# The attention phase of a two-layer block: the same instructions, another order of issue on each engine

**Profiler page.** How to read it: one execution, slowest core, us unless ns; L and a number is a source line. 1 busy time by engine, 2 the same in 40 slices (tenths; PEclk the granted TensorE clock), 3 DMA queues, 4 the chain that set the end, 5 groups by cost and what they waited for, 6 DMA issues and landing times. The chain is left out here.

```text
span 1763.3 us, 31677 instructions; the slowest of 8 cores (1750.9 to 1763.3 us)
## 1 busy us (share of the span) xinstructions
PE 1550.0 (88%) x10042; PEld 1197.6 (68%) x10042; DVE 1234.0 (70%) x3532; ACT 956.3 (54%) x2471; POOL 802.1 (45%) x1672
## 2 busy tenths in 40 slices
PE   6799999999999999999999959999558888876776
PEld 5588888888888888888888734444236666653565
DVE  4367777777777666767675458999747767753997
ACT  3355555555555565655555548898514554443442
POOL 3556465656565655556564336676431211110121
PEclk9899999999999999999999969999769999997898
DMA  5344343433232323232331136222200201001000
GB/s 146 76 122 132 101 121 96 108 84 99 83 99 80 103 79 105 76 106 76 94 89 49 42 117 194 84 78 67 67 28 7 55 7 55 13 7 39 21 28 30
DMA packets 222101, 135.01 MB, mean 77 GB/s; under 512 B 76104, under 2 KB 220656, under 8 KB 221936
## 3 DMA queue, kind: packets, MB, share of 16 engines
q1 hardware_dynamic: 220272, 132.14, 26.9%
q10 hardware_dynamic: 1664, 0.86, 0.2%
HBM read 92.58 MB, written 40.37 MB: 75 GB/s over the span
## 5 line engine op out<-in xcount | busy, mean ns | idle before, releaser
L1007 PE MATMUL a_f<-a_xT,a_Wqgv 128*128 128x256 f32 x768 | 179.3, 383 | 0.1
L449 POOL TENSOR_TENSOR a_rstd<-a_mv,a_lneps 128x4 f32<-128x4 f32 x96 | 19.2, 200 | 312.2 <-DVE a_mv L750 311.4
L1007 PEld LDWEIGHTS a_f<-a_xT,a_Wqgv 128*128 128x128 f32 x768 | 141.3, 191 | 23.1 <-issue 6.3
L742 DVE BATCH_NORM_STATS2 a_stats<-a_x 128x6 f32<-128x256 f32 x384 | 134.1, 411 | 9.0 <-DMA a_x<-in_x 9.0
L488 POOL TENSOR_TENSOR a_Xb<-a_Xb,a_outer 32x14 f32<-32x14 f32 (+6 forms) x448 | 114.2, 255 | 35.1
L484 POOL TENSOR_TENSOR a_outer<-a_Xb,a_Gb 32x14 f32<-32x14 f32 (+6 forms) x448 | 112.3, 251 | 35.3
L1450 PE MATMUL b_g<-b_xT,k_wg 128*128 128x512 bf16 (+1 forms) x384 | 115.8, 383 | 13.4 <-DVE b_h L1410 12.6
L1410 DVE SCALAR_TENSOR_TENSOR b_h<-b_u,b_su,b_si 128x512 f32<-128x512 f32 (+1 forms) x128 | 92.8, 740 | 33.7 <-ACT b_si L1363 29.5
L1397 DVE TENSOR_REDUCE b_parts<-b_h 128x1 f32<-128x1024 f32 x96 | 115.6, 1206 | 0.0
L1450 PE MATMUL b_u<-b_xT,k_wu 128*128 128x512 bf16 (+1 forms) x384 | 115.1, 381 | 0.0
L1325 POOL TENSOR_TENSOR b_h<-b_upp,b_sip 128x512 f32<-128x512 f32 x64 | 81.3, 1270 | 68.8 <-PE b_t L1429 38.7
(11 more groups left out here) (354 smaller groups left out, 4339.4 us busy)
## 6 DMA issues: line engine op xcount, KB each, us to landing
a_x<-in_x SPq DMA_DIRECT2D x64, 256.0 KB, 4.0
a_xT<-in_xT SPq DMA_DIRECT2D x64, 256.0 KB, 4.7
xn_scratch<-a_xno SPq DMA_DIRECT2D x64, 256.0 KB, 2.3
b_x<-xn_scratch SPq DMA_DIRECT2D x32, 512.0 KB, 3.8
a_U_rows<-a_U SPq DMA_DIRECT2D x64, 128.0 KB, 1.8
a_N<-a_N_rows SPq DMA_DIRECT2D x32, 256.0 KB, 2.9
a_M<-a_M_rows SPq DMA_DIRECT2D x32, 256.0 KB, 3.4
h_scratch<-b_h SPq DMA_DIRECT2D x8, 768.0 KB, 6.7
```

The source lines that it names most:

```text
L742: dve.bn_stats(stats[n][p][:, t, :], x[s][:, t, :]).then_inc(s_st[n], 1)
L1007: last = pe.matmul(bank[:, at:at + T], Wqgv[:, m, k, :], xT[s][:, k, :], start=k == 0, stop=k == ND - 1)
```

**Timings so far.**

| what | value |
|---|---|
| time of the kernel, median of 3 runs | 1777.65 us (1776.67 to 1779.13) |
| span of the profiled execution (slowest core; cores 1750.9 to 1763.3) | 1763.3 us |
| PE busy / DVE / ACT / POOL, share of the span | 88% / 70% / 54% / 45% |
| clock granted to PE, mean, both dies | 0.951 |
| PE busy in 0 to 50 us / 50 to 100 us | 27.16 / 42.76 us |
| PE busy in 1000 to 1050 us, where the phase ends | 30.04 us |
| matmuls of `project` in 300 to 900 us, 24 per unit | 480, so 20 units, 30.0 us each |
| `peak_parts` of a unit on DVE (two reductions of 128x512) | 1.26 us |
| the `N` read of `inverse_in` issued | at 500.74 us |
| load of one `x` (256 KB), issue to landing, median | 4.0 us |
| the DVE statistics of a unit: four `bn_stats`, then four `bn_aggr` (0.36 us) | 1.40 + 0.36 us |

**Computes.**

```python
x = x + _L0_attn_ref(_layernorm(x), ...)      # B=64, T=256, D=256, C=128
x = x + _L0_xattn_ref(_layernorm(x), ctx_1024)
x = x + _L0_ffn_ref(_layernorm(x), ...)       # its activation scale: max |.| over all of x
...                                            # a second layer

def _L0_attn_ref(x, ...):
    q = x @ Wq + bq; kr = x @ Wk + bk; v = x @ Wv + bv
    k = kr / max(norm(kr), 1e-12)
    alpha, beta, gate = sigmoid(x @ Wa + ba), sigmoid(x @ Wb + bb), sigmoid(x @ Wg + bg)
    def step(S, inp):
        Sk = einsum('bij,bj->bi', S, k_t)
        S_new = a * (S - b * (Sk[:, :, None] * k_t[:, None, :])) + b * (v_t[:, :, None] * k_t[:, None, :])
        o = einsum('bi,bij->bj', q_t, S_new) * g_t
    return scan(step) @ Wo + bo

def _L0_xattn_ref(h, c):
    return softmax(h @ c.T) @ c
```

**Modification.**

```diff
-    AT = {"load_x": 0, "load_xT": 90, "stats0": 1248, "rstd0": 1531, "rrow": 2480, "xnT": 2882, "xbo": 4100,
-           "kabp": 3950, "kab": 3992, "ab": 4279, "ss": 4211, "arow": 4481, "rk": 4347, "kn": 4491,
...
-           "es": 9721, "etr": 10404, "rs": 10229, "eT": 10467, "co": 10627, "x2": 10643,
-           "stats2": 11211, "rstd2": 10469, "xn": 11588, "peak": 16124, "store": 11654,
...
-           "jp": [5403, 5623, 5843, 6063, 6283, 6503, 6723, 6943, 7163, 7383, 7603, 7823, 8043, 8263, 8483, 8703, 8923, 9143],
...
+    AT = {"load_x": 1381, "load_xT": 1451, "stats0": 88, "rstd0": 64, "rrow": 772, "xnT": 1030, "xbo": 2997,
+          "kabp": 2493, "kab": 2722, "ab": 3171, "ss": 3168, "arow": 2780, "rk": 2229, "kn": 2782,
...
+          "es": 8684, "etr": 8659, "rs": 8616, "eT": 9430, "co": 9434, "x2": 9074, "stats2": 9416,
+          "rstd2": 9819, "xn": 10028, "peak": 11670, "store": 12367, "load_w": 13294, "kept": 236,
...
+          "jp": [3769, 3973, 3983, 3985, 4027, 4101, 4111, 4601, 4860, 5288, 5468, 6792, 6918, 7149, 8550, 9527, 9860, 11024],
...
     PERIOD = 2938
```

More of the change, by code:

```diff
@@ L63, in phase_attention @@
     R3 = 3
-    AT = {"load_x": 0, "load_xT": 90, "stats0": 1248, "rstd0": 1531, "rrow": 2480, "xnT": 2882, "xbo": 4100,
[3 rows of a table removed]
-           "invert": 5759, "inverse_out": 6878, "inverse_in": 6970, "Zp": [7911, 8402, 8698],
[3 rows of a table removed]
-           "load_ctx": 7321, "cxm": 8536, "cxc": 8574, "ctr": 9134, "cT": 9178, "tr": 9508,
[3 rows of a table removed]
-           "load_w": 5, "kept": 4103, "quantise": 4192,
-           "jp": [5403, 5623, 5843, 6063, 6283, 6503, 6723, 6943, 7163, 7383, 7603, 7823, 8043, 8263, 8483, 8703, 8923, 9143],
-           "je": [5513, 5733, 5953, 6173, 6393, 6613, 6833, 7053, 7273, 7493, 7713, 7933, 8153, 8373, 8593, 8813, 9033, 9253]}
+    AT = {"load_x": 1381, "load_xT": 1451, "stats0": 88, "rstd0": 64, "rrow": 772, "xnT": 1030, "xbo": 2997,
[6 rows of a table added]
+          "wop": 7636, "x1": 7254, "load_ctx": 8971, "cxm": 7033, "cxc": 7025, "ctr": 7361, "cT": 7532,
+          "tr": 7823, "stats1": 8336, "x1T": 8632, "rstd1": 7212, "sc": 8365, "nmx": 8369, "nms": 7271,
+          "es": 8684, "etr": 8659, "rs": 8616, "eT": 9430, "co": 9434, "x2": 9074, "stats2": 9416,
+          "rstd2": 9819, "xn": 10028, "peak": 11670, "store": 12367, "load_w": 13294, "kept": 236,
+          "quantise": 2758,
+          "jp": [3769, 3973, 3983, 3985, 4027, 4101, 4111, 4601, 4860, 5288, 5468, 6792, 6918, 7149, 8550, 9527, 9860, 11024],
+          "je": [4283, 4363, 4495, 4574, 4756, 4982, 5293, 5815, 5851, 6423, 6759, 7371, 7734, 7775, 9610, 11623, 12146, 13981]}
     PERIOD = 2938
```

**Predicted.** TensorE was taken to bound the steady attention phase, busy 197.4 of 200 us. Losses of 0.2 and 0.1 us a unit over 30 units make 9 us, less 2 us from fill and drain: 1784.5 us, 8 in 10 within 1769 to 1803.

**Outcome.** Run time went up by 2.6%.

| | before | after |
|---|---|---|
| time, median | 1778.4 us | 1827.4 us |
| ratio after to before, 95% interval | | 1.0257 (1.0227 to 1.0286) |
| span of the profiled execution | 1763.3 us | 1818.8 us |
| period of a unit in the steady part, from one alpha-row matmul to the next | 29.89 us | 31.74 us |
| four key scalings (`kn`) of a unit on VectorE | 0.87 us | 2.91 us |

Each ratio in this text is formed from the undisturbed executions of both kernels, while medians are those of all executions; single executions of either, with one die at a lower clock, took up to some 10% longer. The forecast was 1784.5 us; the kernel is slower by far more.

A forecast was written before the change was run, and what follows sets the result against it.

The forecast's parts named there:

- The direction: Whole kernel: slower by over 0.2% given chance 0.55, within 0.2% 0.19, faster by over 0.2% 0.26.
- VectorE's durations from the trace before: VectorE between the decays and N1: six steps sum to 8.4 us, ending at 516.2, using up N1's 1.49 us idle time.
- the second join of the inverse (N1): On VectorE: slack ahead of it gone, each further 0.1 us goes to TensorE, which waits for it; 0.2 us a unit.
- The loop that was forecast: Last statistics 1.5 us later, through rstd2, invert, read of N and load of x to stats0; 0.1 us a unit.
- the forecast branch: Behind invert: read of N, then load of x, landing 537.2 to 538.5; stats0 on VectorE wants it at 539.1.
- The context product's move (co): On TensorE: only co moves, by some 6 us, no work taken away; next to nothing expected to be won.
- The fill, the drain and the preparing products: Start and end of the phase: preparing products issued as a block into the last inverse's idle time; 2 us won back.

**Why the prediction was wrong.**

The forecast was 1784.5 us (1769 to 1803); measured were 1827.4 us, 2.6% above before (1778.4 us). The direction was right, but the main cause was not in the sum: the step of GpSimd's order that changed was given no term.

**Main cause.** On GpSimd the change puts the bias sum (two additions on 128x512, 2.5 us a unit) behind the key norms. The key norms also release the key scaling on VectorE (four `tensor_scalar` on 128x128, in and out of SBUF), so the two now run side by side, and the scaling takes 2.91 us instead of 0.87. With the bias sum alone put back ahead of the key norms the kernel took 1776.3 us beside 1767.4 of the kernel before (ratio 1.0048, 1.0015 to 1.0080), and with the bias sum left where the change put it but cut to 8 of 256 columns the scaling took 282 ns an instruction and the ratio was 1.0078. The step of the prediction that failed is here: it gave the swap of key norms and bias sum, which stands in the change, no term, and it took VectorE's durations from the trace before and added them as if they did not depend on what GpSimd does meanwhile. The Trainium skill, page "SBUF — State Buffer", section "Who interferes with whom", states that VectorE and GpSimd share one pair of SBUF ports, that a `tensor_scalar` in a 2-port mode takes the pair, and that the one that comes second waits for the whole instruction. The trace of the changed kernel agrees in what it shows: an addition starts 0.04 to 0.06 us ahead of a scaling and takes its 1.27 us, the scaling takes 1.29 to 1.31 us and ends 0.08 us behind it, and scalings with no addition beside them take 0.27 us. Which mode the scaling ran in, no trace shows.

**Why the slower scaling was not absorbed.** The prediction's step was that what VectorE loses goes to TensorE at the second join of the inverse (N1), some 0.2 us a unit. N1 did not bind in the changed kernel: VectorE still waited 0.9 us there for TensorE. What binds is a loop: last statistics, rstd2 (the GpSimd step behind them), centring of the context, invert, rstd1 (the same step for the first residual sum), scaled maxima, exponentials, key squares, table load, alphas, and the alpha rows, with which TensorE's next unit begins. From rstd2 to the alpha rows it takes 19.25 us in the changed kernel and in four variants of it (19.40 in a fifth), and the period follows where rstd2 starts behind the alpha rows: 12.50 us gives 31.74 in the changed kernel, 12.28 gives 31.53 with the context product (co) put back, 10.89 gives 30.14 with the bias sum put back; with both put back, 11.86 gives 31.26. Before the change it started at 10.29 us and the unit took 29.89 us, 0.35 more than this sum: the centring waited 0.28 us for ScalarE, which waited for a join on TensorE. The slack of 0.35 us was there to be read from the trace, had the chain been followed past invert.

**The loop that was forecast.** It was said that the statistics end 1.5 us later and that this comes back by way of invert, the read of N and the load of x. The first half is right in direction only: rstd2 is late by 2.2 us, and with the bias sum put back by 0.6, so in this order most of it comes from the slowed scaling. The second half took the wrong branch behind invert. The load of x did get slower, 4.0 to 6.1 us, but in the changed kernel VectorE waited 11.5 us for it in all against 9.0. The return is through rstd1, which stands behind invert on GpSimd; the whole return was given 0.1 us a unit, where the changed kernel loses 1.85. Once the bias sum is put back and the loop is short, the forecast branch does show: on the slowest core VectorE waits 32 us for x in all.

**The context product's move (co).** It was called nearly neutral. It is not: with the bias sum put back in both, the kernel with co late runs at 1.0048 and the one with co early at 1.0215 of the kernel before, since the late co lets the gram matrix and U come sooner. In exchange it puts co and the residual sum behind it (x2) behind the decays (the scans that follow the key scaling), so that late decays are not hidden by co's work. Putting co back alone moved TensorE's idle time from the key transpose to the alpha rows and won 0.2 us a unit (31.53 against 31.74), which does not show in the ratio (1.0304).

**The fill, the drain and the preparing products.** They were given 2 us in favour. On the median core the first alpha rows start at 27.8 us (27.7 before), and from the last alpha rows to the end of the phase's matmuls it takes 63.6 us (65.1 before): 1.4 us in favour, near what was given, though none of it was tried by itself. The loss lies between: 56.9 us from the first alpha rows to the last, of which 1.85 us by the 29 steps of the steady part are 54 and single longer units the rest. The core with the longest span has 11 us more there; its granted clock in 100 to 300 us was 0.91 (1.00 before), with three units of 34.3 us.

**What is left.** With the bias sum put back the kernel is still 0.5% slower than before, 8.5 us. The same loop gives 30.14 against 29.89 us a unit, 7 us in 29 units, with rstd2 bound by co's start. The waits for x come on top: on the slowest core of that run the units with waits of 1.4 to 3.2 us take 31.3 to 32.9 us. What the other steps of the changed order have in it was not tried.

**What to carry to other kernels.**

In a software-pipelined kernel, follow the chain round until it comes back to the same instruction of the next unit; its length is a period of its own beside that of the busiest engine, and where only a few tenths of a microsecond of slack are left on it, a delay beyond them comes back in every unit. A duration in a trace holds for the neighbours that it had: before moving a step of GpSimd, look at which VectorE instructions it will run beside, above all those that the same semaphore releases. When undoing one part changes nothing, look for a second branch from the same late instruction before dropping the cause.

**What the runs showed of the hardware that was not expected.**

- Two GpSimd additions of 1.25 us held four VectorE scalings of 0.28 us each so long that the four took 2.91 us: in the unit read one took 1289 and one 1309 ns, each ending 0.08 us behind an addition, and the two behind the second addition 274 ns each. VectorE's busy time rose by 61 us in all (1234.0 to 1295.2) with no work added, that of the key scaling by 63 (28.0 to 91.0), so blocked time counts as busy, and a higher busy share here is a sign of waiting.
- The additions themselves did not get longer (mean 1262 and 1268 ns), and the scans and `bn_stats` of VectorE, too, kept their durations (668 and 411 ns in the steady part before, 667 and 409 after).
